# Moving one sample's linear layer from the middle of the last sample to the end of the kernel

## What was changed

In the last sample (7) the linear layer of sample 6 is no longer issued at tile 4. Its first half stands between the up products and the down products of the last tile (after the down products of the tile before), and its second half behind the last down products, ahead of the linear layer of sample 7. The additions move likewise on VectorE, and the store of sample 6 moves behind the last weight load. So that the operands of samples 6 and 7 can stand side by side, sample 7's weights go to new tiles `wm_last_hi/lo`, and its input to the half of `xs_hi/lo` that is free by then.

```diff
@@ SyncE
-                        if n == 5 and not is_at(b, 0):
+                        if n == 5 and not is_at(b, 0) and not is_at(b, LAST):
                             store(b - 1)
...
-            with sp.Fori(1, BATCH) as b:
+            with sp.Fori(1, LAST) as b:
                 load_geglu(b)
+            load_geglu(LAST)
+            store(LAST - 1)
@@ TensorE
+            def mixed_half(layer, b, m):
+                n = sample_no(layer, b)
+                if layer == GEGLU and is_at(b, LAST):
+                    w_hi, w_lo = wm_last_hi, wm_last_lo
+                    x_hi, x_lo = xs_hi[:, 1 - LAST % 2], xs_lo[:, 1 - LAST % 2]
+                else:
+                    w_hi, w_lo = wm_hi, wm_lo
+                    x_hi, x_lo = xm_hi, xm_lo
+                pe.wait_ge(wm_lo_done, CT * n + m + 1)
+                wait(pe, mix_added, CT * n + m + 1 - CT)
+                for c in range(CT):
+                    if m == 0:
+                        pe.wait_ge(xm_lo_done, CT * n + c + 1)
+                    last = three_passes(ps_mix[:, m, :], w_hi[:, c, m * P:(m + 1) * P],
+                                        w_lo[:, c, m * P:(m + 1) * P], x_hi[:, c, :], x_lo[:, c, :],
+                                        start=c == 0, stop=c == CT - 1)
+                last.then_inc(mix_done, 1)
...
-                    if layer == GEGLU and j == 4 and not is_at(b, 0):
+                    if layer == GEGLU and j == 4 and not is_at(b, 0) and not is_at(b, LAST):
                         mixed_linear(1, b - 1)
+                    if layer == GEGLU and is_at(b, LAST) and j == TILES[GEGLU] - 1:
+                        mixed_half(1, LAST - 1, 0)
...
             for_samples(pe, lambda b, parity: walk(GEGLU, b, parity))
+            mixed_half(1, LAST - 1, 1)
             mixed_linear(1, LAST)
@@ ScalarE, split_mix_w and (with xs_hi) split_mix_x
-                wait(act, mix_done, CT * n)
+                to = wm_hi
+                if layer == GEGLU and is_at(b, LAST):
+                    to = wm_last_hi
+                else:
+                    wait(act, mix_done, CT * n)
@@ VectorE (the splits write to the matching lo tiles)
-                        if not is_at(b, 0) and j == 5:
+                        if not is_at(b, 0) and not is_at(b, LAST) and j == 5:
                             add_mix(1, b - 1)
...
             for_samples(dve, lambda b, parity: walk(GEGLU, b, parity))
+            add_mix_half(1, LAST - 1, 0)
             add_out(GEGLU, LAST)
             split_mix_x(1, LAST)
+            add_mix_half(1, LAST - 1, 1)
             add_mix(1, LAST)
```

More of the change, by code:

```diff
@@ L162, in build @@
         wm_lo = sb("wm_lo", [P, CT, DIM], F32R)
+        wm_last_hi = sb("wm_last_hi", [P, CT, DIM], F32R)
+        wm_last_lo = sb("wm_last_lo", [P, CT, DIM], F32R)
         gated = sb("gated", [P, 2, TOKENS])
@@ L373, in down_product @@
                 last.then_inc(down_done, 1)
+            def mixed_half(layer, b, m):
[15 more added lines that the diff above has]
+                last.then_inc(mix_done, 1)
             def mixed_linear(layer, b):
-                n = sample_no(layer, b)
                 for m in range(CT):
[L380 to L389, removed]
+                    mixed_half(layer, b, m)
             def lora_pair(pair):
@@ L470, in split_mix_w @@
                 at = sample_register(b)
-                act.activation(wm_hi[:, :, :], own_w[:, :, at, :], ACT.Copy).then_inc(wm_hi_done, CT)
+                act.activation(to[:, :, :], own_w[:, :, at, :], ACT.Copy).then_inc(wm_hi_done, CT)
             def split_mix_x(layer, b):
@@ L477, in split_mix_x @@
                     act.wait_ge(x_landed[b if isinstance(b, int) and b < 3 else 3], 16)
-                wait(act, mix_done, CT * n)
+                to = xm_hi
+                if layer == GEGLU and is_at(b, LAST):
+                    to = xs_hi[:, 1 - LAST % 2]
+                else:
+                    wait(act, mix_done, CT * n)
                 for c in range(CT):
@@ L484, in split_mix_x @@
                     at = sample_register(b)
-                    act.activation(xm_hi[:, c, :], x[:, at, c, :], ACT.Copy).then_inc(xm_hi_done, 1)
+                    act.activation(to[:, c, :], x[:, at, c, :], ACT.Copy).then_inc(xm_hi_done, 1)
             def split_input(layer, b, parity):
@@ L621, in split_mix_w @@
                 dve.wait_ge(wm_hi_done, CT * sample_no(layer, b) + CT)
-                rest(wm_lo[:, :, :], own_w[:, :, b, :], wm_hi[:, :, :]).then_inc(wm_lo_done, CT)
+                lo, hi = (wm_last_lo, wm_last_hi) if layer == GEGLU and is_at(b, LAST) else (wm_lo, wm_hi)
+                rest(lo[:, :, :], own_w[:, :, b, :], hi[:, :, :]).then_inc(wm_lo_done, CT)
             def split_mix_x(layer, b):
+                lo, hi = xm_lo, xm_hi
+                if layer == GEGLU and is_at(b, LAST):
+                    lo, hi = xs_lo[:, 1 - LAST % 2], xs_hi[:, 1 - LAST % 2]
                 for c in range(CT):
                     dve.wait_ge(xm_hi_done, CT * sample_no(layer, b) + c + 1)
-                    rest(xm_lo[:, c, :], x[:, b, c, :], xm_hi[:, c, :]).then_inc(xm_lo_done, 1)
+                    rest(lo[:, c, :], x[:, b, c, :], hi[:, c, :]).then_inc(xm_lo_done, 1)
             def split_input(layer, b, parity):
@@ L643, in split_weights, with add_mix_half @@
                     .then_inc(ring_lo_done, 1)
+            def add_mix_half(layer, b, m):
+                bias = (mix_bias, base_bias)[layer]
+                dve.wait_ge(mix_done, CT * sample_no(layer, b) + m + 1)
+                dve.scalar_tensor_tensor(out=x[:, b, m, :], in0=ps_mix[:, m, :],
+                                         scalar=bias[:, m:m + 1], in1=x[:, b, m, :],
+                                         op0=ALU.add, op1=ALU.add).then_inc(mix_added, 1)
             def add_mix(layer, b):
-                bias = (mix_bias, base_bias)[layer]
                 for m in range(CT):
[L650 to L653, removed]
+                    add_mix_half(layer, b, m)
             def add_out(layer, b):
```

## What the kernel has to compute

```python
# x: (8 samples, 512 tokens, 256); every stage adds to x
x = x + L0(x)   # linear, weights mixed per sample from 8 experts
x = x + L1(x)   # SwiGLU MLP of one expert, hidden size 512
x = x + L2(x)   # two routed GEGLU experts and a shared one, hidden size 1024 each
# L3: linear with base weights and a sum of LoRA parts, one 256x256 matrix per sample
out = jnp.einsum('btc,oc->bto', x, W_base) + b_base
h = jnp.einsum('btc,erc->bter', x, As)
lora = jnp.einsum('bter,eor,be->bto', h, Bs, w)
x = x + out + lora * SCALING
```

## Baseline

| | |
|---|---|
| measured, median of 3 | 1005.22 us |
| span of the profiled execution | 1001.5 us |
| TensorE matmul busy | 977.9 us (98%), x4304 |
| VectorE busy | 586.5 us (59%) |
| ScalarE busy | 442.6 us (44%) |
| mean DMA rate over the span | 78 GB/s |
| chain that ended last | PE 94%, DVE 3%, ACT 1%, issue 1% |

### Profiler output for the unedited kernel

The page is one execution under the profiler, slowest core; times in us unless marked ns, Lnnn a source line. Parts: engine busy times, 40 slices in busy tenths (PEclk is TensorE's granted clock), DMA queues, the critical chain, the costliest instruction groups (busy, mean ns, idle before and its releaser), DMA issues.

```text
span 1001.5 us, 12842 instructions
## 1 busy us (share of the span) xinstructions
PE 977.9 (98%) x4304; PEld 804.0 (80%) x4304; DVE 586.5 (59%) x811; ACT 442.6 (44%) x694; POOL 21.0 (2%) x12
## 2 busy tenths in 40 slices
PE   6999999999999999999999999999999999999997
PEld 5778778778888888888788888887888888888886
DVE  6887887655555546554545564545554545555554
ACT  3545555444444444444434443444344434443442
POOL 0120220000000000000000000000000000000000
PEclk9999999999999999999999999999999999999999
DMA  8523132211222112211121112111211121112000
GB/s 325 213 95 125 64 114 82 89 49 47 65 67 79 63 64 67 81 64 64 66 84 63 64 64 84 64 64 66 84 63 64 64 84 64 63 64 84 32 1 22
DMA packets 17428, 78.28 MB, mean 78 GB/s; under 512 B 3408, under 2 KB 3664, under 8 KB 17360
## 3 DMA queue, kind: packets, MB, share of 16 engines
q1 hardware_dynamic: 16928, 77.41, 22.5%
q10 hardware_dynamic: 432, 0.01, 0.0%
HBM read 73.23 MB, written 4.19 MB: 77 GB/s over the span
## 4 chain that ended last, share of the span: by engine, by line
PE 94%; DVE 3%; issue 1%; ACT 1%; DMA 0%; SPq 0%; DVEq 0%; ACTq 0%
PE ps_first L324 10%; PE ps_first L326 10%; PE ps_first L325 10%; PE ps_second L326 10%; PE ps_second L324 10%; PE ps_second L325 10%; PE ps_out L324 10%; PE ps_out L326 10%; PE ps_out L325 10%; PE ps_mix L324 1%; PE ps_mix L326 1%; PE ps_mix L325 1%; DVE ring_lo L618 1%; PE ps_mix L401 1%; DMA raw<-mix_w_in 0%
## 5 line engine op out<-in xcount | busy, mean ns | idle before, releaser
L537 ACT ACTIVATE hidden_hi<-hidden 128x512 fp32r<-128x512 f32 x224 | 141.6, 632 | 348.4 <-DVE hidden L684 203.1
L618 DVE TENSOR_TENSOR hidden_lo<-hidden,hidden_hi 128x512 fp32r<-128x512 f32 x224 | 160.3, 716 | 156.4 <-ACT hidden_hi L537 156.4
L684 DVE SCALAR_TENSOR_TENSOR hidden<-ps_second,top_w,gated 128x512 f32<-128x512 f32 x128 | 96.1, 751 | 168.1 <-PE ps_second L326 161.5
L528 ACT ACTIVATE gated<-ps_first 128x512 f32<-128x512 f32 x192 | 114.9, 598 | 169.9 <-PE ps_first L326 169.9
L618 DVE TENSOR_TENSOR ring_lo<-raw,ring_hi 128x768 fp32r<-128x768 f32 x160 | 160.8, 1005 | 5.9 <-ACT ring_hi L512 0.3
L512 ACT ACTIVATE ring_hi<-raw 128x768 fp32r<-128x768 f32 x160 | 133.0, 831 | 0.0
L324 PE MATMUL ps_first<-xs_hi,ring_hi 128*128 128x512 f32 x320 | 125.6, 392 | 7.4 <-DVE ring_lo L618 3.9
L324 PE MATMUL ps_out<-hidden_hi,ring_hi 128*128 128x512 f32 x320 | 124.9, 390 | 3.3 <-DVE hidden_lo L618 1.7
L326 PE MATMUL ps_first<-xs_hi,ring_lo 128*128 128x512 f32 x320 | 124.7, 390 | 0.0
L325 PE MATMUL ps_first<-xs_lo,ring_hi 128*128 128x512 f32 x320 | 124.7, 390 | 0.0
L325 PE MATMUL ps_out<-hidden_lo,ring_hi 128*128 128x512 f32 x320 | 124.7, 390 | 0.0
(11 more groups left out here) (74 smaller groups left out, 1222.9 us busy)
## 6 DMA issues: line engine op xcount, KB each, us to landing
raw<-geglu_w_in SPq DMA_DIRECT2D x64, 768.0 KB, 4.3
raw<-swiglu_w_in SPq DMA_DIRECT2D x16, 768.0 KB, 4.4
out<-x SPq DMA_DIRECT2D x7, 512.0 KB, 3.0
raw<-shared_w_in SPq DMA_DIRECT2D x4, 768.0 KB, 6.5
x<-x_in SPq DMA_DIRECT2D x1, 2560.0 KB, 12.9
raw<-mix_w_in SPq DMA_DIRECT2D x4, 512.0 KB, 6.5
x<-x_in SPq DMA_DIRECT2D x3, 512.0 KB, 10.0
out<-x SPq DMA_DIRECT2D x2, 256.0 KB, 2.0
```

The source lines that it names most:

```text
L528: act.activation(gated[:, j % 2, :], ps_first[:, j % 2, :], ACT.Gelu_apprx_tanh)\
L537: act.activation(hidden_hi[:, j % 2, :], hidden[:, j % 2, :], ACT.Copy).then_inc(hid_hi_done, 1)
L618: return dve.tensor_tensor(out_lo, whole, hi.bitcast(F32), ALU.subtract)
L684: last = dve.scalar_tensor_tensor(out=to, in0=second, scalar=top_w[:, b, k:k + 1], in1=gate, op0=ALU.mult, op1=ALU.mult)
```

## Forecast, written ahead of the run

The prediction took TensorE to bound the last sample, but not its end, where TensorE idles. Its terms, -2.7 + 0.35 + 0.15 = -2.2 us, gave 1003.0 us, range 1001.8 to 1004.5.

## On the chip

The kernel needs nearly the same time, 0.2% less.

After the change the kernel takes 1003.56 us (median of 17 runs, 1000.82 to 1005.51) against 1005.22 us (median of 17 runs of the kernel before, 1002.97 to 1007.73). The ratio is 0.998, 95% interval 0.9971 to 0.9988, which is 2.0 us faster (1.2 to 2.9). The two medians lie 1.7 us apart, the two means 2.0. Single runs of one kernel spread over more than 4 us, so the parts of a change of 2 us are read from the traces, each from a fixed mark.

A forecast was written before the change was run, and what follows sets the result against it.

The forecast's parts named there:

- 12 matmuls cost 2.7 us where TensorE is busy all the time: Tile 4 of the last sample: removing sample 6's linear layer there brings everything behind it 2.7 us forward.
- The second half fits into the 1.63 us of idling before the last linear layer: Before the last linear layer: six matmuls, 1.35 us, fit the wait for xm_lo; their 0.75 us addition costs next to nothing.
- The first half overfills its 0.81 us, and the chain behind moves back by 0.35 us: Before the last down products: 1.35 us of matmuls exceed the idling; x, xm_hi, xm_lo, ps_mix come about 0.35 us later.
- this refund: At the last down products: their first matmul, 0.50 us after idling, is no longer cold, saving about 0.1 us.
- The store of sample 6 makes the last two wait 0.15 us: At the kernel's end: the 512 KB store, just ahead of two of 256 KB, delays the end by 0.15 us through queueing.
- The sum: Whole kernel: -2.7 + 0.35 + 0.15 = -2.2 us, giving 1003.0 us.
- The strongest way to the other side: Stores at the end queue with full landing times: 2.4 us later, 1005.3 us, or 1005.9 with another late addition.
- The chances: Whole kernel: faster by over 0.2% 0.55, within 0.2% 0.39, slower by over 0.2% 0.06.

## Looking back

### Why the prediction held in direction and range, and which two terms were off

The forecast was 1003.0 us (1001.8 to 1004.5), 2.2 us faster. Measured were 1003.56 us against 1005.22, ratio 0.998 with an interval of 0.9971 to 0.9988, so 2.0 us (1.2 to 2.9). The main cause is that 12 matmuls of the linear layer of sample 6 left the walk over the last sample's tiles, where TensorE has no gap, and returned where it waited for other engines. The stretch from the first up matmul of the third tile of the last sample to its last up matmul fell from 90.89 to 88.18 us; with the matmuls back at tile 4 and their additions at tile 5, and all else as after, it was 90.89 us again, and the time 1004.77 us, ratio to before 1.0001 (0.9992 to 1.0011).

- **12 matmuls cost 2.7 us where TensorE is busy all the time.** Right: 2.71 us in the traces. The price was read from the spacing (72 matmuls in 16.00 us), not from the 0.39 us that each is listed with, which would have promised 4.7 us.
- **The second half fits into the 1.63 us of idling before the last linear layer.** Right: with the first half back at tile 4 and the second alone at the end, the way from the last up matmul to the last addition was 8.85 us, against 8.82 with both back at tile 4. Its addition on VectorE, behind the splits, held nobody up: in the kernel after it ran from 992.94 to 993.68 us, and TensorE wrote that bank again at 993.96.
- **The first half overfills its 0.81 us, and the chain behind moves back by 0.35 us.** The mechanism was right, the size a little high: counted from the last up matmul, the last linear layer started 0.21 us later (6.06 against 5.85 us) and the last addition 0.23 us. The last down products began 0.38 us later, as forecast, but their first matmul took 0.39 us in place of 0.50, and its successor came 0.23 us behind it in place of 0.34, so the addition of the result started only 0.25 us later (3.82 us after the last up matmul against 3.57). The forecast named this refund, but took 0.35 where its own 0.4 less 0.1 gives 0.3, and the rows 0.38 less 0.11, which is 0.27. Against the kernel with only the first half back at tile 4 the cost is 0.27 us; two traces with the same work at the end differ by up to 0.07. The Trainium skill, "TensorE: Matmul & The Clock Gate", section "Part 2: What happens when you issue a matmul", says that the drain of one matmul overlaps the fill of the next, so that in a row they come closer together than each one lasts. The trace agrees: listed at 0.39 us, they start 0.23 us apart. What the first after a wait costs more is read from the rows alone.
- **The store of sample 6 makes the last two wait 0.15 us.** This step failed. With that store left out the way from the last addition to the end was 3.19 us, with it 3.14, and in the kernel before 3.24: no cost to a tenth of a microsecond. The estimate let the second store end 0.9 us after the first had landed, and the third 0.9 us after the second (its rounded end times stand 0.2 us apart, not 0.15). But a landing time is not all transfer. In the kernel after, the 512 KB store was issued at 993.72 us, and no data moved until 994.50. Then its data and those of the first 256 KB store, issued at 994.94, moved without a gap and were through before 996.75. The last store was issued near 996.3, its data moved only from 997.00 on, and between 996.75 and 997.00 the DMA engines did nothing. So the first store can hold up the second, but not the last, which alone ends the kernel. The landing times say the same: 2.0 us for 256 KB and 2.8 to 2.9 for twice that leave, as an estimate, about 1.1 us that doesn't grow with size. The Trainium skill says this in kind in "DMA: Bandwidth & Descriptors", section "Anatomy of one DMA — SWDGE (gpsimd) path": a fixed part of about 2.0 us, mostly the wait for the write to be confirmed, beside one that grows with size. It states this for transfers that GpSimd issues; SyncE issued these. The kind agrees, but here the fixed part is nearer to 1.1 us, and some 0.8 us of it lies ahead of the data.
- **The sum.** With the terms as measured, 2.71 less 0.23, and 0.10 less at the end (no more than two spans rounded to 0.1 us can differ by), the traces give 2.6 us against the forecast 2.2. Both costs were forecast too high, so they did not cancel. The interval of the measured ratio, 1.2 to 2.9 us, holds 2.2 and 2.6; that its middle, 2.0, lies nearer to the forecast is the spread of the runs and no merit of the sum.
- **The strongest way to the other side**, stores that queue with their full landing times, 2.4 us: ruled out, as leaving out the store of sample 6 took no time off the end.
- **The chances** of 0.55 for more than 0.2% faster and 0.39 for no more reflect a gain at the bound itself, and the ratio of 0.998 came out there.

Which idle stretch takes the work matters. With both halves behind the last down products the walk was as short (88.17 us), but the end grew by 1.25 us, because 2.72 us of matmuls don't fit into 1.63 us.

### What to carry to other kernels

Work that is independent of the end of a kernel is a filler for the waits there, if it now stands in a stretch bound by the same engine. Cut it to the size of each wait: 1.36 us into 1.63 us cost nothing, 1.36 us into 0.81 us cost 0.27 us, 2.72 us into 1.63 us cost 1.25 us. Its operands need tiles that the last piece of work does not overwrite. Its follow-up counts too: the addition of the second half stood behind the critical splits of VectorE and cost nothing; no run put it ahead of them.

### What the runs showed that was not expected

The spread from run to run is 4 us and more, and in the profiled executions it is made early, where all kernels are the same. The third tile of the last sample came at 898.26 us in the kernel after, at 898.48 in the kernel before, and at 901.13 in the one with both halves behind. Two things in the first 75 us differ.

**A split that takes four times as long.** In the execution with both halves behind, a GpSimd and a VectorE row:

```profile
64.51 3.63 POOL L322 TENSOR_TENSOR shared_lo<-raw,shared_hi 128x1536 f32 x1 [0.24 <-POOL shared_hi L319]
```

```profile
64.74 4.22 DVE L641 TENSOR_TENSOR ring_lo<-raw,ring_hi 128x768 fp32r<-128x768 f32 x1
```

The median of the 160 such splits is 0.96 us. This one ran beside GpSimd's subtraction and took 4.22 us, and TensorE then waited 2.38 us for it. At this place it took 4.17 to 4.22 us in five of the six profiled executions; in the kernel before, GpSimd's subtraction met two other splits there, of 2.10 and 2.56 us. GpSimd starts when its weights have landed (its first instruction here came at 62.80 us in this execution and at 60.85 in the kernel after), and TensorE's wait came out between 1.56 and 2.49 us. That the two engines slow one another is how these rows read; no run moved the GpSimd work to test it.

**TensorE's clock.** The same execution around 70 us, start rows, then windows (stretch, its us, busy us of PE, PEld, DVE, ACT, POOL, then the granted clock, DMA share, GB/s):

```profile
69.01 0.50 PE L329 MATMUL ps_first<-xs_hi,ring_hi 128*128 128x512 f32 x1 [2.38 <-DVE ring_lo L641]
...
71.05 0.63 PE L330 MATMUL ps_second<-xs_lo,ring_hi 128*128 128x512 f32 x1
```

```profile
70.00:72.00 2.00, 2.00 (x7) 1.53 (x7) 1.68 (x3) 2.00 (x5) 0.00 (x0) 0.59 0.92 332
72.00:76.00 4.00, 4.00 (x16) 3.21 (x15) 3.67 (x6) 1.46 (x4) 0.00 (x0) 0.78 0.08 31
```

The same place in the execution of the kernel after:

```profile
67.08 0.50 PE L329 MATMUL ps_first<-xs_hi,ring_hi 128*128 128x512 f32 x1 [1.68 <-DVE ring_lo L642]
```

```profile
70.00:72.00 2.00, 2.00 (x10) 1.51 (x10) 2.00 (x4) 1.22 (x3) 0.00 (x0) 1.00 0.28 117
72.00:76.00 4.00, 4.00 (x19) 3.27 (x18) 3.25 (x5) 1.95 (x3) 0.00 (x0) 1.00 0.00 0
```

And in the execution with everything back at tile 4:

```profile
69.11 0.50 PE L329 MATMUL ps_first<-xs_hi,ring_hi 128*128 128x512 f32 x1 [2.46 <-DVE ring_lo L639]
```

```profile
70.00:72.00 2.00, 2.00 (x11) 1.53 (x10) 1.59 (x3) 2.00 (x4) 0.00 (x0) 1.00 0.87 292
```

In the first, TensorE waited 2.38 us, and soon after, though busy, it ran at half its clock for some 3 us: 0.63 us for a matmul in place of 0.39, 23 matmuls in 6 us in place of 29, which is about 1.4 us. In the second it waited 1.68 us and kept its full clock. The length of the wait does not decide this alone: the third waited longer, 2.46 us, and kept its full clock too. That execution had its stretch at half clock earlier, around 42 us, behind a wait of 1.93 us. In all, four of the six executions had one such stretch while TensorE worked, each behind a wait for a split of 1.78 to 2.38 us, while waits of 1.84, 1.88, 2.46 and 2.49 us were followed by none. The Trainium skill, "TensorE: Matmul & The Clock Gate", section "HAM oscillation — how this bites in real kernels", says that a wait for data can drop the clock so that the work after it starts slow. The four stretches agree; what decides between two waits of like length stays open. The times agree on the size: of the 27 runs of the kernel before that stand beside the experiments, the 7 with a granted clock of 0.999 or 1.0 over the whole span have a median of 1004.06 us, the 20 with 0.998 one of 1005.44.

So two executions differ by more than the change is worth before it acts. Why the weights land at different times was not tried.
